# A fused attention and clustering kernel: pooling over two axes at once, an addition moved from VectorE to ScalarE, and other steps for reciprocals, statistics and projections

## The chip, the cores and the metric

The kernel runs on one core of a Trainium2 chip. The metric is the device time in microseconds of one launch over all 16 samples; lower is better.

## The reference

Two layers work on x of 16 samples x 384 channels x 1024 points (32 x 32), in float32, each on group-normalised input (32 groups) and each added to its input:

```python
x = x + _L0_conv_ref(_gn(x), ...)   # softmax attention: 12 heads of 32 channels over 1024 points, then a projection
x = x + _L1_conv_ref(_gn(x), ...)   # clustering: 8 heads of 48 channels, the image folded into 4 quadrants
...
centers = _adaptive_avg_pool(f, PROP, PROP)            # 16 centres of a quadrant, means of 4 x 4 points
sim = jax.nn.sigmoid(sim_beta + sim_alpha * jnp.einsum('bmc,bnc->bmn', cen_n, tok_n))
idx = jnp.argmax(sim, axis=1)                          # each point keeps its nearest centre alone
sim = sim * mask
agg = (jnp.einsum('bmn,bnc->bmc', sim, v2) + vc) / (sim.sum(-1, keepdims=True) + 1.0)
out = jnp.einsum('bmn,bmc->bnc', sim, agg)             # then a projection
```

## The kernel before, in words

**Windows and steps.** The program is written out by hand for five engines, which meet only in semaphores. Its unit is the window: the attention of one sample, with the clustering layer of the sample before it woven in. There is a first window, 14 in a hardware loop (two per iteration), a last one and a tail that has only clustering. A window has 48 steps S (`SPAN`); three groups of four heads take 16 steps each, and in each of these a step is one block of 128 keys for 512 queries.

**What a step does.** TensorE makes four score tiles of 128 x 512 (`scores`, L659), ScalarE exponentiates them (`weights`, L826), TensorE multiplies by the values of the step before (L674), and GpSimd adds the exponentials up (L1222) in two instructions of 128 x 1024. Each step has also four `max` items: a score tile computed ahead for the row maxima (L456), which VectorE reduces (L911).

**Items and their ring.** All else on TensorE is an item in a list per step (`window_work`, from `attention_work` and `layer1_work`): `qk` chunks of keys and queries (L463, table `QK_AT`), value tiles, denominators (`den`, L566), projections (`proj`), group statistics, and for each quadrant q of the clustering layer, at `NUM_AT` = 20, 26, 32, 38: features (`fa`, `fb`, `fc`, L616), similarities (`num`), aggregation (`agg`, L634) and output (`outa`, `outb`, read by VectorE at L1068). Items write four PSUM banks in turn. TensorE starts item i only when ScalarE or VectorE has freed item i - 4, so an engine that is late by more than the ring stops TensorE. A score tile needs the exponential of the tile three before it.

**Extras.** Work that needs no bank is put into steps by `vector_extras`, `scalar_extras` and `pool_extras`. VectorE runs one extra after each of its items, in order: reciprocals of the softmax denominators (`recip`, L1100, four of 128 x 128 per head group), statistics of the next sample's tiles (`stats`, L1106, on the tile `xc`, loaded by the sync engine at L410 and L426), pooling in two stages (`pool`, L1120, over rows of 4, then `pooled`, L1127, six small ones), and `similarity` in eight parts: minimum, add 1 (L1077), add 1 and compare (L1079), weigh (L1082), maximum (L1085), compare (L1087), reciprocal (L1089), multiply (L1091). The minimum is wanted because ScalarE leaves exp of the negated logit in `ch_a` (`sim_exp`, L819): the sigmoid is 1 / (1 + that). ScalarE has `norm0` (L799, the next sample normalised out of `xc` in halves; the tile is loaded again twice in between, L413 and L419), `pooled` (L806) and `xn1` (L815). GpSimd scales the attention output by the reciprocals (`scale`, L1185) and takes inverse roots (L1189, L1195, L1201, L1206).

The order on each engine is fixed by these tables; nothing is scheduled at run time.

## Time and profile before

| | |
|---|---|
| median of 3 runs | 5133.26 us (5128.05 to 5137.53) |
| profiled execution, its own time | 5130.83 us |
| its span, first to last instruction | 5129.0 us |
| mean granted TensorE clock | 0.971 |
| busy: TensorE | 4870.6 us (95%) |
| busy: VectorE | 3363.0 us (66%) |
| busy: ScalarE | 2391.5 us (47%) |
| busy: GpSimd | 3498.8 us (68%) |

Names of engines in the rows: PE is TensorE, PEld its weight loads, DVE VectorE, ACT ScalarE, POOL GpSimd, SPq the sync engine's queue. Lines are those of the kernel before. A step begins with its first score tile (L659); the windows of the loop begin 311 us and 315 us apart in turn. In rows of one window the eighth is used (its step 0 begins at 2202.9 us), and once the ninth (2515.6 us).

### The profile page before, as it was taken

Reading aid. Unit: us, or ns where it says so; the run is one execution under the profiler, and the core shown is the slowest. Engines: PE = TensorE matmul, PEld = TensorE weight load, DVE = VectorE, ACT = ScalarE, POOL = GpSimd, SP = SyncE. Lnnn points to the kernel's source line nnn. Section 1 sums busy time; section 2 is a strip of 40 time slices with the busy share of each in tenths; the row PEclk is TensorE's granted clock in tenths of the full one; section 3 lists DMA queues with packets and bytes.
Section 4 is the critical chain, followed back from the end, with each engine's and each line's share of the span. In section 5 each row is a group of like instructions: output and inputs, shape, how many; then the busy total and the mean of one; then the engine's idle time right before and its main releaser. Section 6 shows DMA issues by size and latency. Waiting matters only on the chain.

```text
span 5129.0 us, 84258 instructions
## 1 busy us (share of the span) xinstructions
PE 4870.6 (95%) x22265; PEld 2703.1 (53%) x22265; DVE 3363.0 (66%) x5895; ACT 2391.5 (47%) x4855; POOL 3498.8 (68%) x1556
## 2 busy tenths in 40 slices
PE   6999999999999999999999999999999999999987
PEld 3455555455554555545555555555555555555545
DVE  4767676676766666666666666666676576766753
ACT  2545444454544544445454454544545444454442
POOL 1887676677766676766767667667767676767671
PEclk8999999999999999999999999999999999999998
DMA  3221121212112121122111212112121211212100
GB/s 99 59 56 42 52 59 30 65 38 66 49 32 64 41 66 48 26 65 51 55 48 29 79 34 61 42 53 55 34 65 38 68 48 32 63 42 61 32 25 13
DMA packets 118530, 254.86 MB, mean 50 GB/s; under 512 B 35200, under 2 KB 39936, under 8 KB 118016
## 3 DMA queue, kind: packets, MB, share of 16 engines
q1 hardware_dynamic: 118016, 248.88, 18.6%
q8 instruction: 216, 3.54, 0.3%
q14 instruction: 298, 2.44, 0.2%
HBM read 71.01 MB, written 25.17 MB: 19 GB/s over the span
## 4 chain that ended last, share of the span: by engine, by line
PE 79%; DVE 9%; issue 6%; ACT 2%; SPq 1%; POOL 1%; DMA 1%; DVEq 0%; ACTq 0%; POOLq 0%
PE bank L674 13%; PE bank L456 12%; PE bank L659 12%; PE bank L463 10%; PE bank L610 5%; PE bank L588 5%; PE bank L469 5%; PE bank L616 3%; DVE mx L911 3%; PE bank L646 2%; PE bank L634 2%; PE bank L621 2%; PE bank L628 2%; PE bank L566 1%; PE bank L635 1%
## 5 line engine op out<-in xcount | busy, mean ns | idle before, releaser
L1222 POOL TENSOR_TENSOR psums<-psums,prob 128x1024 f32<-128x1024 f32 x1152 | 2701.4, 2369 | 623.9 <-ACT prob L826 616.7
L911 DVE TENSOR_REDUCE mx<-bank 128x1 f32<-128x512 f32 x3072 | 1988.8, 676 | 723.3 <-PE bank L456 676.6
L826 ACT ACTIVATE prob<-bank 128x512 f32<-128x512 f32 x3072 | 1626.0, 604 | 676.8 <-PE bank L659 592.9
L456 PE MATMUL bank<-ks,qs 96*128 96x512 f32 x3072 | 1388.7, 454 | 63.0 <-DVE mx L911 38.7
L659 PE MATMUL bank<-qs,ks 98*128 98x512 f32 x3072 | 1393.4, 454 | 39.2 <-ACT prob L826 31.5
L1222 POOL TENSOR_TENSOR psums<-prob 128x1024 f32<-128x1024 f32 x192 | 453.7, 2385 | 856.4 <-PE bank L566 776.3
L674 PE MATMUL bank<-prob,vt 128*32 128x512 f32 x6144 | 849.7, 626 | 0.0
L456 PEld LDWEIGHTS bank<-ks,qs 96*128 96x128 f32 x3072 | 595.1, 194 | 467.9 <-issue 167.3
L659 PEld LDWEIGHTS bank<-qs,ks 98*128 98x128 f32 x3072 | 590.3, 192 | 323.3 <-ACT prob L826 123.4
L463 PE MATMUL bank<-xn,wqkv 128*128 128x512 f32 x1152 | 552.0, 616 | 29.6 <-DVE mx L911 25.7
L463 PEld LDWEIGHTS bank<-xn,wqkv 128*128 128x128 f32 x1152 | 215.3, 196 | 322.0 <-issue 238.4
L1100 DVE RECIPROCAL rden<-rden 128x128 f32<-128x128 f32 x384 | 360.2, 939 | 20.3 <-ACT rden L765 19.3
L469 PE MATMUL bank<-wqkv,xn 128*128 128x256 f32 (+2 forms) x1488 | 315.8, 350 | 9.0 <-DVE mx L911 5.5
L616 PE MATMUL bank<-xn,wf 128*128 128x256 f32 x1152 | 293.7, 398 | 31.4 <-DVE xr L1068 15.5
L469 PEld LDWEIGHTS bank<-wqkv,xn 128*128 128x128 f32 x1488 | 235.8, 195 | 160.0 <-DVE mx L911 89.7
L610 PE MATMUL bank<-wv,xn 128*128 128x384 f32 x768 | 281.2, 504 | 0.0
L616 PEld LDWEIGHTS bank<-xn,wf 128*128 128x128 f32 x1152 | 218.0, 196 | 111.0 <-issue 54.5
L588 PE MATMUL bank<-ao,wproj 128*128 128x512 f32 x576 | 269.9, 606 | 0.0
L674 PEld LDWEIGHTS bank<-prob,vt 128*32 128x32 f32 x6144 | 122.5, 109 | 242.7 <-ACT prob L826 182.2
L781 ACT ACTIVATE sqt<-bank,cols 128x256 f32<-128x256 f32 x192 | 91.2, 475 | 301.3 <-PE bank L616 301.3
L1206 POOL TENSOR_TENSOR rn<-nsq,cst 128x16 f32<-128x16 f32 x64 | 185.9, 2905 | 45.5 <-DVE nsq L1040 45.5
L924 DVE TENSOR_TENSOR qst<-bank,qst 128x512 fp32r<-128x512 f32 x96 | 66.4, 691 | 219.3 <-ACT qst L758 198.1
(116 smaller groups left out, 3831.2 us busy)
## 6 DMA issues: line engine op xcount, KB each, us to landing
ks<-kst SPq DMA_DIRECT2D x576, 128.0 KB, 2.3
qs<-qst SPq DMA_DIRECT2D x1152, 64.0 KB, 2.0
xc<-x SPq DMA_DIRECT2D x75, 512.0 KB, 3.6
xr<-x SPq DMA_DIRECT2D x51, 512.0 KB, 4.6
y<-xr SPq DMA_DIRECT2D x48, 512.0 KB, 3.6
qs<-nmp SPq DMA_DIRECT2D x192, 8.0 KB, 1.9
wqkv<-qkv_t SPq DMA_DIRECT2D x1, 1728.0 KB, 10.3
cst<-consts SPq DMA_DIRECT2D x1, 604.5 KB, 6.5
```

Source lines behind the costliest of these rows:

```text
L456: return mm(out, qs[0:96, half_buf, h, qt * P:qt * P + P], ks[0:96, buf, h, kh * 512:kh * 512 + 512], start=True, stop=True)
L463: last = mm(out[:, :], wqkv[:, k, w0 + g * P:w0 + g * P + P], xn[:, k, n0:n0 + 512], start=(k == 0), stop=(k == KC - 1))
L469: last = mm(out[:, 0:c1 - c0], xn[:, k, t * P:t * P + P], wqkv[:, k, 2 * C + c0:2 * C + c1], start=(k == 0), stop=(k == KC - 1))
L588: last = mm(out[:, :], wproj[:, k, oc * P:oc * P + P], ao[:, k, half * 512:half * 512 + 512], start=(k == 0), stop=(k == KC - 1))
L610: last = mm(out[:, 0:C], xn1[:, k, hf * P:hf * P + P], wv[:, k, :], start=(k == 0), stop=(k == KC - 1))
L616: last = mm(out[:, 0:QT], wf[:, k, d * P:d * P + P], xn1[:, k, :], start=(k == 0), stop=(k == KC - 1))
L659: mm(score[(4 * S + h) % 3][:, :], ks[0:KROWS, win.ks(g), h, kb * P:kb * P + P], qs[0:KROWS, (2 * g + half) % 3, h, :], start=True, stop=T ...
L674: last = mm(obank[r, :], vt0[:, tkb, tg * P + 32 * h:tg * P + 32 * h + 32], prob[:, (2 * T + h // 2) % 6, (h % 2) * 512:(h % 2) * 512 + 51 ...
L826: nc.scalar.activation(prob[:, (2 * S + h // 2) % 6, (h % 2) * 512:(h % 2) * 512 + 512], score[(4 * S + h) % 3][:, :], ACT.Exp, scale=SCAL ...
L911: return v.tensor_reduce(mx[:, half, i, m % 2:m % 2 + 1], out[:, :], AX.X, ALU.max)
L1100: ins = v.reciprocal(r, r)
L1222: nc.gpsimd.tensor_tensor(psums[:, p, :], so_far, prob[:, (2 * S + p) % 6, :], ALU.add).then_inc(sum_done, 1)
```

## The change

- The addition of 1 to `ch_a` is taken out of `similarity` (both L1077 and the one inside L1079) and done by ScalarE: a second activation on the 128 x 256 tile, behind a semaphore wait for the exponential. `least` is dense now, the comparison is a plain `tensor_tensor`, and the reciprocal shares a part with the second maximum: six parts, three in each of two steps.
- Pooling is one `tensor_reduce` per channel chunk over two axes, 128 x 1024 to 128 x 64, at steps 8, 10 and 12. It leaves the result in `ft` in the image's order; ScalarE's `pooled` reorders it, in six activations of 32 columns instead of three of 64.
- Reciprocals go one to a step (n+1 to n+4) instead of two, and GpSimd's `scale` to n+5 instead of n+3, but for the head group whose denominators come at step 1; that of step 41 has 1, 2, 2, 3 for its reciprocals.
- `stats` goes from steps 10, 12, 14 to 4, 6, 14, into a buffer of its own (`st6c`), and the two loads of `xc` that go with it move ahead in the sync engine's order.
- `norm0` halves go from steps 20, 20, 21, 21, 22, 22 to 20, 20, 21, 22, 23, 23.
- `qk` chunks go from steps 11, 13 and 23 to 12, 15 and 24.

```diff
-QK_AT = {4: 3, 10: 0, 11: 1, 13: 2, 19: 3, 23: 0, 27: 1, 29: 2, 35: 3, 41: 0, 44: 1, 46: 2}
+QK_AT = {4: 3, 10: 0, 12: 1, 15: 2, 19: 3, 24: 0, 27: 1, 29: 2, 35: 3, 41: 0, 44: 1, 46: 2}
...
-        at[n + 1] += [("recip", (H, 0)), ("recip", (H, 1))]
-        at[n + 2] += [("recip", (H, 2)), ("recip", (H, 3))]
+        for i, later in enumerate((1, 1, 2, 2) if H == 5 else (1, 2, 2, 3) if H == 4 else (1, 2, 3, 4)):
+            at[n + later].append(("recip", (H, i)))
     if kind in ("first", "full"):
-        for c, n in enumerate((10, 12, 14)):
+        for c, n in enumerate((4, 6, 14)):
             at[n].append(("stats", c))
...
-        at[9] += [("moments1", 0), ("pool", 0), ("pool", 1)]
-        at[10] += [("shift1", 0), ("pool", 2)]
-        at[11] += [("pooled", 0), ("pooled", 1), ("pooled", 2)]
+        at[8].append(("pool", 0))
+        at[9].append(("moments1", 0))
+        at[10] += [("shift1", 0), ("pool", 1)]
+        at[12].append(("pool", 2))
...
-            at[n + 2] += [("sim", (q, i)) for i in range(4)]
-            at[n + 3] += [("sim", (q, i)) for i in range(4, 8)]
+            at[n + 2] += [("sim", (q, i)) for i in range(3)]
+            at[n + 3] += [("sim", (q, i)) for i in range(3, 6)]
...
-        for k, n in ((2, 20), (0, 21), (1, 22)):
-            at[n] += [("norm0", (k, 0)), ("norm0", (k, 1))]
+        for k, half, n in ((2, 0, 20), (2, 1, 20), (0, 0, 21), (0, 1, 22), (1, 0, 23), (1, 1, 23)):
+            at[n].append(("norm0", (k, half)))
...
-        at[n + 3].append(("scale", H))
+        at[n + (5 if H < 5 else 3)].append(("scale", H))
...
+                    if g == 0 and win.ahead:
+                        sp.wait_ge(stat_done, win.count(KC, 1))
+                        sp.dma_start(xc[:, :], x[after, P:2 * P, :]).then_inc(x_in, 16)
                     if win.attends:
                         sp.wait_ge(freed_dve, win.freed(win.number(("nm", 1), g))[1])
                         maxima((2 * g + 1) % 3)
+                    if g == 0 and win.ahead:
+                        sp.wait_ge(stat_done, win.count(KC, 2))
+                        sp.dma_start(xc[:, :], x[after, 2 * P:3 * P, :]).then_inc(x_in, 16)
...
-                    if g == 0 and win.ahead:
-                        for k in (1, 2):
-                            sp.wait_ge(stat_done, win.count(KC, k))
-                            sp.dma_start(xc[:, :], x[after, k * P:k * P + P, :]).then_inc(x_in, 16)
...
                         for k in range(KC):
-                            ins = nc.scalar.activation(pxs[:, k, :], pxs[:, k, :], ACT.Identity,
-                                                       bias=sc1[:, k, 1:2], scale=scp[:, k:k + 1])
+                            for f1 in range(2):
+                                half = slice(32 * f1, 32 * f1 + 32)
+                                ins = nc.scalar.activation(pxs[:, k, half].rearrange("p (f w h) -> p f w h", f=2, w=4),
+                                                           ft[:, k, half].rearrange("p (w f h) -> p f w h", w=4, f=2),
+                                                           ACT.Identity, bias=sc1[:, k, 1:2], scale=scp[:, k:k + 1])
...
-                        nc.scalar.activation(ch_a, ch_a, ACT.Exp, bias=nbeta, scale=nalpha).then_inc(sexp_ready, 1)
+                        nc.scalar.activation(ch_a, ch_a, ACT.Exp, bias=nbeta, scale=nalpha).then_inc(sexp, 1)
+                        act.wait_ge(sexp, win.count1(QUADS, a + 1))
+                        nc.scalar.activation(ch_a, ch_a, ACT.Identity, bias=ones[:, 0:1]).then_inc(sexp_ready, 1)
...
                     elif i == 1:
-                        link(v.tensor_scalar(least, least, 1.0, None, ALU.add))
+                        link(v.tensor_tensor(hmview(simm), hmview(ch_a), over_centres(least), ALU.is_equal))
                     elif i == 2:
-                        link(v.scalar_tensor_tensor(out=hmview(simm), in0=hmview(ch_a), scalar=1.0, in1=over_centres(least),
-                                                    op0=ALU.add, op1=ALU.is_equal))
-                    elif i == 3:
                         link(v.tensor_tensor(hmview(simm), hmview(simm),
                                              first_w.unsqueeze(1).to_broadcast((P, 2 * HEADS1, CENT)), ALU.mult))
+                    elif i == 3:
+                        v.reciprocal(share, least).then_inc(chain, 1)
+                        linked[0] += 1
+                        link(v.tensor_reduce(mw[:, :], hmview(simm), AX.X, ALU.max))
...
                     elif kind == "pool":
-                        ins = v.tensor_reduce(pool1[:, a, :], xr[:, a, :].rearrange("p (n i) -> p n i", i=4), AX.X, ALU.add)
...
+                        ins = v.tensor_reduce(ft[:, a, 0:64].rearrange("p (w x) -> p w x", w=8),
+                                              xr[:, a, :].rearrange("p (w i x j) -> p w x i j", w=8, i=4, j=4), AX.XY, ALU.add)
```

How the change moves instructions on VectorE, at three places of a window in the loop. In the rows `rden` are the denominators, `mx` the row maxima, `xc` the next sample's tile; REGISTER_ALU are waits' counts.

Step 10, before, from the first maximum's extra on:

```order
L1098 REGISTER_ALU
L1100 RECIPROCAL rden<-rden 128x128
L1001 REGISTER_ALU
L911 TENSOR_REDUCE mx<-bank 128x1
L1100 RECIPROCAL rden<-rden 128x128
L1001 REGISTER_ALU
L911 TENSOR_REDUCE mx<-bank 128x1
L1104 REGISTER_ALU
L1106 BN_STATS st<-xc 128x6 x2
L999 REGISTER_ALU
L923 TENSOR_TENSOR kst<-bank,kst 128x512
```

and in the change:

```order
L1104 REGISTER_ALU
L1106 RECIPROCAL rden<-rden 128x128
L1010 REGISTER_ALU
L920 TENSOR_REDUCE mx<-bank 128x1
L1123 REGISTER_ALU
L916 TENSOR_SCALAR gst<-gst 32x1
L1010 REGISTER_ALU
L920 TENSOR_REDUCE mx<-bank 128x1
L1126 TENSOR_REDUCE ft<-xr 128x64
L1008 REGISTER_ALU
L932 TENSOR_TENSOR kst<-bank,kst 128x512
```

The second reciprocal and the statistics have left the step; the group shift (`gst`), which waits for GpSimd, and a pooling have come ahead of the keys' low part.

Step 22, the first part of quadrant 0's similarity, before:

```order
L911 TENSOR_REDUCE mx<-bank 128x1
L1077 TENSOR_SCALAR least<-least 128x16
L887 REGISTER_ALU
L1001 REGISTER_ALU
L911 TENSOR_REDUCE mx<-bank 128x1
L1079 SCALAR_TENSOR_TENSOR simm<-ch_a,least 128x256
L887 REGISTER_ALU
L1001 REGISTER_ALU
L911 TENSOR_REDUCE mx<-bank 128x1
L1082 TENSOR_TENSOR simm<-simm,cst 128x256
```

and in the change:

```order
L920 TENSOR_REDUCE mx<-bank 128x1
L1086 TENSOR_TENSOR simm<-ch_a,least 128x256
L896 REGISTER_ALU
L1010 REGISTER_ALU
L920 TENSOR_REDUCE mx<-bank 128x1
L1088 TENSOR_TENSOR simm<-simm,cst 128x256
```

The TENSOR_SCALAR is gone, and the comparison stands one maximum earlier.

Step 28, quadrant 1's similarity beside quadrant 0's output (`xr`), before:

```order
L1075 TENSOR_REDUCE least<-ch_a 128x16
L887 REGISTER_ALU
L1001 REGISTER_ALU
L911 TENSOR_REDUCE mx<-bank 128x1
L1077 TENSOR_SCALAR least<-least 128x16
L887 REGISTER_ALU
L1001 REGISTER_ALU
L911 TENSOR_REDUCE mx<-bank 128x1
L1079 SCALAR_TENSOR_TENSOR simm<-ch_a,least 128x256
L887 REGISTER_ALU
L1001 REGISTER_ALU
L1068 SCALAR_TENSOR_TENSOR xr<-bank,cols,xr 128x16x16 x2
```

and in the change:

```order
L1106 RECIPROCAL rden<-rden 128x128
L1010 REGISTER_ALU
L920 TENSOR_REDUCE mx<-bank 128x1
L1084 TENSOR_REDUCE least<-ch_a 128x16
L896 REGISTER_ALU
L1010 REGISTER_ALU
L920 TENSOR_REDUCE mx<-bank 128x1
L1086 TENSOR_TENSOR simm<-ch_a,least 128x256
L896 REGISTER_ALU
L1010 REGISTER_ALU
L1077 SCALAR_TENSOR_TENSOR xr<-bank,cols,xr 128x16x16 x2
```

A reciprocal has come in ahead, and the comparison is still the last extra before the output is read.

## Rows read from the trace of the kernel before

**Rows 1.** The page: busy time by engine, and the chain by engine.

```profile
PE 4870.6 (95%) x22265; PEld 2703.1 (53%) x22265; DVE 3363.0 (66%) x5895; ACT 2391.5 (47%) x4855; POOL 3498.8 (68%) x1556
...
PE 79%; DVE 9%; issue 6%; ACT 2%; SPq 1%; POOL 1%; DMA 1%; DVEq 0%; ACTq 0%; POOLq 0%
```

**Rows 2.** Stretches: stretch, length, busy by engine, clock, DMA; loop, then steps 9-13.

```profile
326.90:4709.60 4382.70, 4231.73 (x19518) 2359.01 (x19517) 2937.04 (x5152) 2089.48 (x4256) 3061.71 (x1359) 0.98 0.19 50
...
378.27:411.79 33.52, 30.17 (x139) 14.80 (x137) 29.22 (x58) 14.19 (x29) 23.17 (x12) 0.95 0.18 48
...
sum 482.86, PE 437.13 PEld 212.34 DVE 409.49 ACT 199.22 POOL 327.79; mean PE 31.22 PEld 15.17 DVE 29.25 ACT 14.23 POOL 23.41
```

**Rows 3.** Stretches, steps 22-23: the loop's first window, and the sum over all 14.

```profile
460.45:475.84 15.39, 13.27 (x58) 7.30 (x56) 14.45 (x19) 9.23 (x19) 14.02 (x7) 1.00 0.12 37
...
sum 240.20, PE 204.96 PEld 110.59 DVE 195.32 ACT 129.30 POOL 197.78; mean PE 14.64 PEld 7.90 DVE 13.95 ACT 9.24 POOL 14.13
```

**Rows 4.** Stretches, steps 28-29: the sum over the loop's 14 windows.

```profile
sum 247.75, PE 209.89 PEld 121.14 DVE 211.52 ACT 98.33 POOL 165.90; mean PE 14.99 PEld 8.65 DVE 15.11 ACT 7.02 POOL 11.85
```

**Rows 5.** Waits of TensorE by releaser: total us, times, longest us.

```profile
PE bank L456 <- DVE mx L911: 38.7, 60, 4.3
...
PE bank L463 <- DVE mx L911: 25.7, 29, 0.9
...
PE bank L616 <- DVE xr L1068: 15.5, 14, 1.1
...
PE bank L456 <- ACT ft L782: 10.3, 14, 1.4
```

**Rows 6.** Groups of instructions by form: busy us, mean ns | idle before.

```profile
L1100 DVE RECIPROCAL rden<-rden 128x128 f32<-128x128 f32 x384 | 360.2, 939 | 20.3 <-ACT rden L765 19.3
...
L1077 DVE TENSOR_SCALAR least<-least 128x16 f32<-128x16 f32 x64 | 109.2, 1706 | 0.1
...
L1120 DVE TENSOR_REDUCE ft<-xr 128x256 f32<-128x1024 f32 x48 | 58.1, 1212 | 0.5
...
L1106 DVE BATCH_NORM_STATS2 st<-xc 128x6 f32<-128x512 f32 x90 | 57.3, 679 | 0.0
...
L1079 DVE SCALAR_TENSOR_TENSOR simm<-ch_a,least 128x256 f32<-128x256 f32 x64 | 46.3, 723 | 0.2
...
L819 ACT ACTIVATE ch_a<-ch_a,cols 128x256 f32<-128x256 f32 x64 | 38.8, 606 | 3.9 <-DVE ch_a L1056 3.9
...
L1127 DVE TENSOR_REDUCE pxs<-ft 128x32 f32<-128x128 f32 x96 | 32.5, 381 | 0.0
```

**Rows 7.** Timelines of four engines, steps 21-23: start, us, what [idle before].

```profile
2343.30 4.14 DVE L1077 TENSOR_SCALAR least<-least 128x16 f32<-128x16 f32 x1
...
2349.32 2.42 DVE L1082 TENSOR_TENSOR simm<-simm,cst 128x256 f32<-128x256 f32 x1
...
2342.47 0.49 PE L659 MATMUL bank<-qs,ks 98*128 98x512 f32 x1 [0.46 <-ACT prob L826]
...
2346.45 0.82 ACT L799 ACTIVATE xn<-xc,sc 128x512 f32<-128x512 f32 x1 [3.54 <-DMA xc<-x]
...
2340.37 7.04 POOL L1222 TENSOR_TENSOR psums<-psums,prob 128x1024 f32<-128x1024 f32 x3
```

**Rows 8.** Timelines of VectorE and GpSimd, step 28.

```profile
2386.86 1.15 DVE L1077 TENSOR_SCALAR least<-least 128x16 f32<-128x16 f32 x1
...
2388.74 1.82 DVE L1079 SCALAR_TENSOR_TENSOR simm<-ch_a,least 128x256 f32<-128x256 f32 x1
...
2385.62 4.66 POOL L1222 TENSOR_TENSOR psums<-psums,prob 128x1024 f32<-128x1024 f32 x2 [1.40 <-ACT prob L826]
```

**Rows 9.** Load of `xc` in the ninth window; median to landing; VectorE's maxima in step 4.

```profile
2534.38 0.36 SPq L410 DMA_DIRECT2D xc<-x  x1
...
xc<-x SPq DMA_DIRECT2D x75, 512.0 KB, 3.6
...
2539.07 1.87 DVE L911 TENSOR_REDUCE mx<-bank 128x1 f32<-128x512 f32 x3
```

More of the change, by code:

```diff
@@ L107 @@
          for kind, flat in FLAT.items()}
-CHAIN_FULL = 45
+CHAIN_FULL = 40
 def vector_extras(kind):
@@ L338, in conv_kernel @@
         rn_ready = sem("rn_ready")
+        sexp = sem("sexp")
         sexp_ready = sem("sexp_ready")
@@ L1105, in extra @@
                         for half in range(2):
-                            ins = v.bn_stats(st6[:, a, half, :], xc[:, half * 512:half * 512 + 512])
+                            ins = v.bn_stats(st6c[:, a, half, :], xc[:, half * 512:half * 512 + 512])
                         ins.then_inc(stat_done, 1)
```

19 lines of the change are left out of this document (4 added, 15 removed).

## The prediction

> **What bounds the kernel now.** I read first the page: TensorE is busy 95% of the span, the others 47 to 68%, and the chain that ended last runs 79% through TensorE and 9% through VectorE [rows 1]. So the time is TensorE's work, plus the places where it stops, plus what a lower clock costs. A change that takes no work from TensorE, as this one, can only win back the last two. I looked for them by stretches. In the 14 windows of the loop TensorE is idle 4382.7 - 4231.7 = 151.0 us, 10.8 per window [rows 2]. Three places hold most of it: steps 9 to 13 with 482.9 - 437.1 = 45.7 us [rows 2], steps 22 and 23 with 240.2 - 205.0 = 35.2 us [rows 3], steps 28 and 29 with 247.8 - 209.9 = 37.9 us [rows 4]; together 118.8 of the 151. VectorE is busy 29.25 of 34.5 us, 13.95 of 17.2 and 15.11 of 17.7 there [rows 2 to 4], against 67% over the loop [rows 2]. The waits say the same: TensorE stops for a bank that VectorE frees late (L911, L1068), and in step 23 once per window for ScalarE (L782) [rows 5].
>
> **The clock** is the second price. In steps 9 to 13 it is granted at 0.95 with TensorE busy 30.17 us, so 30.17 x 0.95 = 28.7 us at full clock; 14 such are 401, and the sum shows 437.1: 36 us are lost to stretches at 1.2 GHz [rows 2]. In steps 22 and 23 the window at 1.00 has 13.27 us, 14 of them 186, against 205.0: 19 us [rows 3].
>
> **What makes VectorE late.** In step 22 the addition of 16 numbers (L1077) takes 4.14 us and ends at 2347.44, where three additions of GpSimd end at 2347.41; L1082 then takes 2.42 [rows 7]. In step 28 L1077 takes 1.15 us; L1079, begun at 2388.74, ends at 2390.56, where GpSimd ends at 2390.28 [rows 8]. So these instructions stand still while GpSimd runs. L1077 is 1.71 us in the mean, L1079 0.72 [rows 6]. In steps 9 to 11 it is bulk: poolings, reciprocals in pairs and statistics one behind the other. In step 23 ScalarE has waited 3.54 us for the second load of `xc` [rows 7], and with it all behind it in its queue.
>
> **The sum, per part, over the loop.**
>
> Steps 9 to 13. VectorE loses 3 x 1.21 + 6 x 0.38 of pooling and 4 x 0.68 of statistics, 8.6 us [rows 6]; it gains two of the new poolings, the third being in step 8. The new one is not in the trace: from below the old first stage, which reads the same 1024 elements in 1.21; from above 1024 at the pace of the second stage (381 ns for 128), 3.05 us. I take 1.21, same instruction and same elements read. So 29.25 - 8.6 + 2.4 = 23.0 us, against 28.7 of TensorE at full clock, of which one query chunk goes to step 15. Reciprocals only spread. In step 10 a reciprocal, a shift that waits for GpSimd's root, and a pooling still follow one another, so I leave one stop of the longest size of that wait, 0.9 us [rows 5], per window: 45.7 - 12.6 = 33 us won.
>
> Its clock. The drops come among these stops; if the stops go, I give back four fifths of the 36: 29 us (bounds 0 and 36). Of the 19 of steps 22 and 23, one half, since ScalarE's wait stays: 9 (bounds 0 and 19).
>
> Steps 22 and 23. VectorE loses L1077, 4.14 us; the comparison starts earlier instead, and may stand until GpSimd ends: 0.4 to 2.4 us (L1079's mean less its stops; L1082) [rows 6, 7]. I take about 1, as L1079's mean. `norm0`'s third load has a step more to land, which ends most of the 3.54. ScalarE's added pass costs 0.61 [rows 6] and a wait for its own result, 0.1 to 0.6, say 0.2; half a `norm0`, 0.82 [rows 7], leaves step 21 for it, so the stop of 0.46 us in step 22 [rows 7] stays. I leave that and one of 0.9: 14 x 1.36 = 19; 35 - 19 = 16 won.
>
> Steps 28 and 29. I expect step 28 as it is: the comparison now comes where L1077 was, still inside GpSimd's second addition, and ends with it, at the same moment as L1079 now; `outa` waits behind it, and TensorE behind that (15.5 us in 14 waits for L1068 [rows 5]). A reciprocal (0.94) comes in ahead of it, but in the shade of the stop. In step 29 the blocked comparison stands one maximum later, so the query chunk's bank is free before it: of the 29 waits of L463, 14 are here, 14 x 0.87 = 12 us won [rows 5]. Bounds 0 and 38.
>
> Elsewhere. Statistics of 1.4 us each in steps 4 and 6 and a pooling in step 8, in steps outside the three stretches, where only 32 us of idle time is left in the whole loop (151.0 - 118.8): nothing; without that cover up to 3 x 1.4 us per window. Steps 34 to 36: 2 us. The last window has the same stops, once: 6 us. ScalarE gets 4 x 0.8 us and three more small activations per window, under 5 us on an engine at 48% [rows 2]: nothing outside step 21. `scale` (GpSimd) moves into steps where its queue has slack until the next denominators: nothing. The sync engine's loads of `xc` now stand ahead of `maxima` and of the queries' stacking, which have a step or more to spare: nothing. In the tail VectorE's shorter pooling and ScalarE's longer sigmoid cancel within 2 us.
>
> Sum: 33 + 29 + 9 + 16 + 12 + 2 + 6 = 107 us. The profiled execution took 5130.8 us, 2.4 under the median of the runs; 5131 - 107 = **5024 us**.
>
> **The port, by the Trainium skill.** The Trainium skill, SBUF — State Buffer, section "Who interferes with whom", says that a VectorE instruction with two inputs in SBUF, not only one in a two-port mode, is locked out while a GpSimd instruction reads SBUF. By that, replacing a `tensor_scalar` by a `tensor_tensor` moves the wait to the comparison and does not end it. It is the first rival. The trace agrees: L1082 and L1079 end 0.3 us after GpSimd [rows 7, 8].
>
> **Rivals.**
> 1. *The stop moves to the comparison.* It and the weighing behind it are each held 2.4 us in step 22 and steps 22 and 23 win nothing, nor their clock. For it: L1082 is held so now [rows 7]. Against: L1077 stood through two of GpSimd's instructions, the others through one. 107 - 16 - 9 - 2 = 80 won: 5051 us. Chance 0.12.
> 2. *The clock does not come back*, as it falls also elsewhere (0.98 over the loop [rows 2]). 107 - 38 - 3 = 66: 5065 us. Chance 0.16.
> 3. *The two-axis pooling is slow*, 3.05 us: 3.7 us more in steps 10 and 12, and steps 9 to 13 win neither idle time nor clock: 107 - 33 - 29 - 4 = 41: 5090 us. Chance 0.07.
> 4. *More than forecast*: no stop left in steps 9 to 13 and 22 to 23, and the clock full: 46 + 35 + 36 + 19 + 12 + 2 + 10 = 160: 4971 us. Chance 0.10.
> 5. *Slower: VectorE waits for the tile of the next sample in step 4.* The load is issued at 2534.38 and lands 3.6 us later, at 2538.0; the statistics come after the first maximum of 2539.07, at 2539.7: 1.7 us to spare [rows 9]. If it came later, all maxima behind would wait, and TensorE after some 3 us of ring. To eat 107 us, 7 per window, it would have to land 7 + 1.7 + 3 = 12 us late. At 16 us late: 15 x 11.3 = 170 - 107: 5194 us. Against: 75 loads with a median of 3.6 [rows 9]. Chance 0.04.
> 6. *No difference*: the moved items make as many stops as they end, in steps 12, 15 and 24: 5131 us. Chance 0.04.
>
> **The numbers.** The forecast has 0.47; its own range is 4995 to 5050. To hold eight times in ten the range takes in rivals 1 and 2 and part of 3 and 4: 4978 to 5080 us. A measurement of this kernel can tell about 0.2%, 10 us. All but rivals 5 and 6 are faster by more: faster 0.93, same 0.03, slower 0.04.
>
> **What would show it.** Steps 9 to 13 of a window: under 30 us, clock 1.00, pooling at 1.2 us. Steps 22 and 23: no VectorE instruction over 2.5 us, ScalarE's wait for `xc` under 1 us. Step 28: TensorE still idle some 1.7 us; step 29 none. It would be wrong if TensorE's idle time in the loop stayed over 110 us, if the comparison stood through two of GpSimd's instructions, or if new waits stood in steps 4, 10, 12 or 24.

## The result and the profile after

The changed kernel takes 4961.04 us in the median of 4 runs (4960.66 to 4972.41), against 5135.22 us for the kernel before on the same chip: a ratio of 0.9671, 95% interval 0.9655 to 0.9687, 3.3% faster. The forecast was 5024 us with a range of 4978 to 5080: the sign was right, the size too small by 63 us, and the time lies 17 us below the range. The profiled execution took 4961.3 us, 169.5 less than that of before, where 107 were forecast.

The page after: busy time by engine, and the chain by engine.

```profile
PE 4780.1 (96%) x22265; PEld 2685.5 (54%) x22265; DVE 3297.1 (66%) x5735; ACT 2434.4 (49%) x4967; POOL 3512.8 (71%) x1556
...
PE 85%; DVE 5%; issue 4%; ACT 3%; SPq 1%; POOL 1%; DMA 0%; ACTq 0%; DVEq 0%; POOLq 0%
```

Stretches after (as [rows 2 to 4]): the loop; then of the ninth window steps 9 to 13, 22 and 23, 28, 29; then the sums over the loop's 14 windows of steps 9 to 13, 22 and 23, 28 and 29.

```profile
329.59:4552.26 4222.67, 4144.59 (x19518) 2343.94 (x19517) 2879.09 (x5012) 2126.93 (x4354) 3075.35 (x1359) 0.99 0.20 52
...
2492.01:2518.03 26.02, 25.37 (x132) 13.42 (x131) 22.92 (x45) 14.12 (x31) 21.57 (x10) 1.00 0.09 22
2568.89:2579.79 10.90, 10.59 (x51) 6.52 (x50) 10.26 (x17) 9.08 (x19) 10.59 (x6) 1.00 0.18 51
2609.26:2618.80 9.54, 7.73 (x36) 4.84 (x35) 7.91 (x12) 3.39 (x7) 5.58 (x3) 1.00 0.01 2
2618.80:2625.81 7.01, 7.00 (x32) 3.88 (x30) 6.28 (x12) 3.63 (x8) 4.65 (x2) 1.00 0.00 1
...
sum 364.23, PE 354.94 PEld 188.03 DVE 320.97 ACT 197.83 POOL 302.41; mean PE 25.35 PEld 13.43 DVE 22.93 ACT 14.13 POOL 21.60
...
sum 152.47, PE 148.18 PEld 91.24 DVE 143.46 ACT 127.05 POOL 148.08; mean PE 10.58 PEld 6.52 DVE 10.25 ACT 9.07 POOL 10.58
...
sum 231.83, PE 206.23 PEld 122.30 DVE 198.75 ACT 98.33 POOL 143.38; mean PE 14.73 PEld 8.74 DVE 14.20 ACT 7.02 POOL 10.24
```

The first column is the stretch, then its length and each engine's busy time; length less PE is TensorE's idle time. The loop is 160.0 us shorter. TensorE's idle time in it fell from 151.0 to 78.1 us: in steps 9 to 13 from 45.7 to 9.3, in 22 and 23 from 35.2 to 4.3, in 28 and 29 from 37.9 to 25.6, and there step 28 keeps its 1.81 us while step 29 has none. TensorE's busy times of the first two stretches can't be set against those of before, because query projections left them; their clock can: 1.00.

TensorE's waits after (total us, times, longest us), to set beside [rows 5]:

```profile
PE bank L663 <- ACT prob L835: 26.8, 25, 5.2
PE bank L620 <- DVE xr L1077: 25.9, 16, 3.3
...
PE bank L460 <- DVE mx L920: 21.4, 22, 6.4
```

The wait of the score tiles for ScalarE's features (10.3 us) is gone, that of the query projections (25.7) too; that of step 28 for the output, L620 for `xr`, grew from 15.5 to 25.9, as the other half of that stop, which had been a wait for a maximum, fell to it.

Timelines after, of VectorE, GpSimd and ScalarE in step 22, then of VectorE, GpSimd and TensorE in step 28 (start, us, what, [idle before]):

```profile
2572.12 0.94 DVE L1086 TENSOR_TENSOR simm<-ch_a,least 128x256 f32<-128x256 f32 x1
...
2573.79 1.76 DVE L1088 TENSOR_TENSOR simm<-simm,cst 128x256 f32<-128x256 f32 x1
...
2570.41 7.40 POOL L1222 TENSOR_TENSOR psums<-psums,prob 128x1024 f32<-128x1024 f32 x3 [0.32 <-ACT prob L835]
...
2577.03 0.83 ACT L803 ACTIVATE xn<-xc,sc 128x512 f32<-128x512 f32 x1
...
2614.23 2.30 DVE L1086 TENSOR_TENSOR simm<-ch_a,least 128x256 f32<-128x256 f32 x1
...
2611.59 4.67 POOL L1222 TENSOR_TENSOR psums<-psums,prob 128x1024 f32<-128x1024 f32 x2 [1.42 <-ACT prob L835]
...
2617.59 1.56 PE L620 MATMUL bank<-xn,wf 128*128 128x256 f32 x6 [1.59 <-DVE xr L1077]
```

Where L1077 stood 4.14 us [rows 7], the comparison takes 0.94, in the midst of three additions of GpSimd that follow one another without a gap. ScalarE's pass over `xc` in step 23 has no wait before it. In step 28 the comparison ends at 2616.53, where GpSimd's second addition ends at 2616.26, and TensorE waits behind it.

**The clock.** Added up from the records of the granted clock, TensorE spent 191.3 us of the loop at 1.2 GHz before (75.1 of it in step 10, 6.8 in step 13, 41.0 in step 23, 41.0 in step 0, 27.4 in steps 18 and 31), and 51.2 after (34.1 in step 0, 17.1 in steps 18, 31 and 37). Each such microsecond costs half of itself where TensorE is busy, as two rows of group 3 show below: 140 fewer are some 70 us. The largest stop that is left is in step 0, 2.0 us per window before and 2.1 after; the change doesn't touch it, and two thirds of the time that is left at 1.2 GHz stand there.

### The profile page after: what moved, and what is told of

The parts are those of the page before. It is cut to its first block, busy times and chain, and to the rows that moved or that the text cites. A ratio compares the mean times of both kernels' runs of the same rounds, so it can differ in the third digit from the quotient of the medians.

```text
span 4959.5 us, 84135 instructions
## 1 busy us (share of the span) xinstructions
PE 4780.1 (96%) x22265; PEld 2685.5 (54%) x22265; DVE 3297.1 (66%) x5735; ACT 2434.4 (49%) x4967; POOL 3512.8 (71%) x1556
## 3 DMA queue, kind: packets, MB, share of 16 engines
q8 instruction: 216, 3.54, 0.3%
## 4 chain that ended last, share of the span: by engine, by line
PE 85%; DVE 5%; issue 4%; ACT 3%; SPq 1%; POOL 1%; DMA 0%; ACTq 0%; DVEq 0%; POOLq 0%
PE bank L460 14%; PE bank L678 13%; PE bank L663 13%; PE bank L467 10%; PE bank L473 6%; PE bank L614 5%; PE bank L592 5%; PE bank L620 4%; PE bank L650 2%; DVE mx L920 2%; PE bank L638 2%; PE bank L625 2%; PE bank L570 1%; PE bank L654 1%; PE bank L632 1%
## 5 line engine op out<-in xcount | busy, mean ns | idle before, releaser
L663 PE MATMUL bank<-qs,ks 98*128 98x512 f32 x3072 | 1374.3, 448 | 35.4 <-ACT prob L835 26.8
L460 PE MATMUL bank<-ks,qs 96*128 96x512 f32 x3072 | 1378.7, 451 | 27.6 <-DVE mx L920 21.4
L678 PE MATMUL bank<-prob,vt 128*32 128x512 f32 x6144 | 828.3, 611 | 0.0
L460 PEld LDWEIGHTS bank<-ks,qs 96*128 96x128 f32 x3072 | 590.9, 192 | 399.0 <-issue 141.8
L663 PEld LDWEIGHTS bank<-qs,ks 98*128 98x128 f32 x3072 | 586.3, 191 | 309.0 <-ACT prob L835 103.7
L620 PE MATMUL bank<-xn,wf 128*128 128x256 f32 x1152 | 283.8, 388 | 30.0 <-DVE xr L1077 25.9
L620 PEld LDWEIGHTS bank<-xn,wf 128*128 128x128 f32 x1152 | 213.0, 190 | 99.4 <-issue 38.1
L788 ACT ACTIVATE vt<-bank 128x384 f32<-128x384 f32 x128 | 63.0, 492 | 282.8 <-PE bank L614 282.8
```

The costliest lines, as they stand in the source:

```text
L460: return mm(out, qs[0:96, half_buf, h, qt * P:qt * P + P], ks[0:96, buf, h, kh * 512:kh * 512 + 512], start=True, stop=True)
L620: last = mm(out[:, 0:QT], wf[:, k, d * P:d * P + P], xn1[:, k, :], start=(k == 0), stop=(k == KC - 1))
L663: mm(score[(4 * S + h) % 3][:, :], ks[0:KROWS, win.ks(g), h, kb * P:kb * P + P], qs[0:KROWS, (2 * g + half) % 3, h, :], start=True, stop=T ...
L678: last = mm(obank[r, :], vt0[:, tkb, tg * P + 32 * h:tg * P + 32 * h + 32], prob[:, (2 * T + h // 2) % 6, (h % 2) * 512:(h % 2) * 512 + 51 ...
```

## The experiments

Eighteen kernels, in five groups. All are timed against the kernel before. "Stop" is TensorE's idle time per window of the loop, before matmuls that waited over 50 ns; "1.2 GHz" is the time at that clock, summed over the loop's 14 windows, in and just behind these steps. Half of it is its price. All of it comes from one profiled execution of each kernel: the same stop of 1.9 to 2.1 us in step 23 had 41 us at 1.2 GHz behind it before, 48 in e2, 14 in f1 and 58 in f2, so differences of 20 us in these columns prove nothing.

| kernel | ratio, 95% | stops 9-13 | 1.2 GHz 10-13 | stops 22-24 | 1.2 GHz 23-25 | stops 28-30 |
|---|---|---|---|---|---|---|
| before | 1 | 3.26 | 82 | 2.52 | 41 | 2.69 |
| similarity alone (e1) | 1.0006 (.9997-1.0016) | 3.36 | 75 | 2.26 | 44 | 2.88 |
| pooling operation alone (e2) | .9960 (.9946-.9974) | 2.70 | 75 | 2.45 | 48 | 2.69 |
| steps alone (e3) | .9904 (.9884-.9925) | 2.54 | 75 | 1.87 | 31 | 1.57 |
| all but similarity (e4) | .9754 (.9738-.9771) | .68 | 0 | 1.87 | 44 | 1.57 |
| after | .9671 (.9655-.9687) | .66 | 0 | .40 | 0 | 1.82 |

**1. The parts alone.** Each kernel is the one before with a part of the change, or the change without it. e1 has the addition on ScalarE and the six-part similarity; e2 the one-operation pooling, run where its two-stage fellow began, so that only the second stage leaves the table:

```diff
         at[9] += [("moments1", 0), ("pool", 0), ("pool", 1)]
         at[10] += [("shift1", 0), ("pool", 2)]
-        at[11] += [("pooled", 0), ("pooled", 1), ("pooled", 2)]
```

e3 has the new steps of reciprocals, `scale`, statistics with their loads, `norm0` and `qk`, with old pooling and similarity.

> The kernel before with the new similarity alone (addition on ScalarE, six parts); pooling and all steps as before. Theory A (each stop is local, and the clock returns where its stop goes): steps 22 to 23 lose about half of their 35 us of idle time, since ScalarE still waits there for the load of xc, steps 28 to 29 lose 12 us, steps 9 to 13 stay at 46 us and clock 0.90 to 0.95; with half of the 19 us of clock 35 to 45 us faster, ratio 0.991 to 0.993. Theory B (the lock on the port only moves to the comparison): under 12 us faster, ratio over 0.9975, and the comparison stands 2 us or more in step 22.

> The kernel before with the pooling in one operation alone (and ScalarE's reordering), at steps 9, 9 and 10. Theory A: VectorE loses 2.3 us of work per window in steps 9 to 11, which is less than the 3.3 us of stops there; 14 x 1.5 to 14 x 2.3 us of idle time and a third of the 36 us of clock, 30 to 45 us faster, ratio 0.991 to 0.994. Theory C (the clock is lost by any stop in these steps, so a part of the relief brings back none of it): 15 to 25 us faster, ratio 0.995 to 0.997, clock of steps 9 to 13 still 0.90 to 0.95.

> The kernel before with the other steps alone: query and key chunks, reciprocals and scale, statistics and their loads, halves of norm0; pooling in two stages at steps 9 to 11 and the old similarity. Theory A: steps 9 to 13 lose 2.7 us of statistics per window and one chunk, so 25 to 35 us of idle time and half or more of the 36 us of clock; in steps 22 to 23 the wait for xc goes (10 us) and the addition of 4 us stays: 55 to 80 us faster, ratio 0.984 to 0.989. Theory C: 35 to 50 us faster, clock of steps 9 to 13 still under 0.97.

> The changed kernel with the similarity of before (addition on VectorE, eight parts). Theory A: steps 9 to 13 as in the changed kernel (26.0 us, clock 1.00); steps 22 to 23 get a stop of 1 to 2 us back and steps 28 to 29 their 12 us: 30 to 50 us slower than the changed kernel, 5.0 ms, ratio to before 0.973 to 0.977. Theory B: within 12 us of the changed kernel, ratio 0.966 to 0.969.

Measured: nothing, 0.4% and 1.0% alone, 2.5% for all but the similarity, 3.3% together. So e1 went as its theory B and e2 as its theory C had it. e3 won less than its theory A said and lies at theory C. e4's ratio is that of its theory A, but the 12 us of steps 28 and 29 did not come back, as it said: that part was wrong. And the parts don't add: the similarity is worth nothing on the kernel before and 0.8% (.9754 to .9671) on the rest. In e1 the wait moved whole to the comparison, as rival 1 had it (VectorE, GpSimd):

```profile
2656.88 4.38 DVE L1080 TENSOR_TENSOR simm<-ch_a,least 128x256 f32<-128x256 f32 x1
...
2653.93 7.03 POOL L1222 TENSOR_TENSOR psums<-psums,prob 128x1024 f32<-128x1024 f32 x3
```

In e4 the stop stands in step 24: with eight parts the second comparison of the similarity begins only there, and is held 1.87 us; with six it is in step 23 and takes 1.20. Its step 24 in the ninth window:

```profile
2597.80:2610.81 13.01, 11.15 (x44) 5.29 (x42) 7.68 (x13) 3.95 (x8) 4.29 (x2) 0.87 0.22 52
```

**2. What ends the stops of steps 22 and 23.** The old trace showed two engines late at once: VectorE, held 4.14 us, and ScalarE, waiting 3.54 us for a tile [rows 7]. The parts at issue, on the kernel before:

```diff
-        at[n + 3].append(("scale", H))                               (e10, e11, e14)
+        at[n + (5 if H < 5 else 3)].append(("scale", H))
...
-        for k, n in ((2, 20), (0, 21), (1, 22)):                     (e13, e14)
-            at[n] += [("norm0", (k, 0)), ("norm0", (k, 1))]
+        for k, half, n in ((2, 0, 20), (2, 1, 20), (0, 0, 21), (0, 1, 22), (1, 0, 23), (1, 1, 23)):
+            at[n].append(("norm0", (k, half)))
```

e11 is e10 with e1's similarity, e6 the changed kernel with the old `norm0`.

> The kernel before with one edit: GpSimd's scale at n+5 instead of n+3 (step 22 instead of 20 for the denominators of step 17). Theory D (the 4.1 us of L1077 in step 22 is GpSimd's phase, set by scale in step 20, and not the instruction): in step 22 the addition takes under 2 us, the comparison or the weighing at most 2.4 us, steps 22 to 23 lose 10 to 20 us of idle time over the loop: 15 to 35 us faster, ratio 0.993 to 0.997. Theory E (the addition in its two-port form is what stands): L1077 still over 3.5 us, ratio within 0.002 of 1.

> The kernel before with the new similarity and scale at n+5. Theory D: the comparison, which took 4.4 us in step 22 with the similarity alone, takes under 2.4 us, and the pair is worth more than its parts, 20 to 50 us, ratio 0.990 to 0.996. Theory E: no better than the similarity alone, ratio 0.999 to 1.002.

> The kernel before with one thing of the change: the halves of norm0 at steps 20, 20, 21, 22, 23, 23 instead of two each at 20, 21, 22, so ScalarE's load of the second tile has longer to land. Theory A, two causes stand beside one another in steps 22 and 23 (VectorE held behind GpSimd 4.1 us, ScalarE waiting 3.5 us for the tile), so to end one wins little: VectorE's addition in step 22 still takes 4.1 us, the stop that TensorE makes for a maximum (now 19.7 us in the sum) stays or grows, the one for ScalarE goes, steps 22 and 23 keep over 25 of their 35 us of idle time, and the time is within 10 us of the kernel before (ratio .998 to 1.001). Theory B, ScalarE's wait alone makes the stops: idle time of the two steps under 12 us and the time 30 to 45 us shorter (ratio .991 to .994).

> The kernel before with two things of the change: the halves of norm0 spread over steps 20 to 23, and GpSimd's scaling two steps later, which alone took the addition of step 22 from 4.14 to 0.66 us and won no time. Theory A (two parallel causes): both are gone here, so the idle time of steps 22 and 23 falls from 35 to under 12 us, the stretches at 1.2 GHz of step 23 (41 us in 8 windows) go, and the time is 25 to 45 us shorter (ratio .991 to .995), which neither part does alone. Theory B (a third cause, the statistics and query projections in steps 19 to 24, holds them): the idle time stays over 25 us and the ratio is .998 to 1.002.

> The changed kernel with norm0's halves back at steps 20, 21, 22, two each. Theory A (two parallel causes, both needed): ScalarE waits again 2 to 3.5 us for the tile and TensorE for ScalarE; the idle time of steps 22 and 23 rises from 4.3 us to 20 to 35, with some time at 1.2 GHz in step 23, and the kernel is 20 to 45 us slower than the changed one, ratio against the kernel before .971 to .976. Theory B (the similarity's or VectorE's part alone made the win): within 8 us of the changed one, ratio .966 to .969.

| kernel | ratio, 95% | VectorE held in step 22 | ScalarE waits for `xc` | stops 22-24 | 1.2 GHz 23-25 |
|---|---|---|---|---|---|
| scale (e10) | 1.0012 (1.0002-1.0022) | no, L1077 0.66 us | yes | 2.47 | 61 |
| similarity, scale (e11) | 1.0021 (1.0011-1.0032) | no, 1.27 | yes | 2.30 | 51 |
| norm0 (e13) | 1.0037 (1.0024-1.0049) | yes, L1077 6.44 | no | 4.10 | 55 |
| norm0, scale (e14) | .9917 (.9898-.9935) | no, 0.68 | no | .23 | 17 |
| after with old norm0 (e6) | .9820 (.9802-.9838) | no, 0.93 | yes | 2.45 | 48 |

Either part alone wins nothing, both together 0.8%, as e14's theory A had it: two causes side by side, either of which makes the whole stop. e10 was to be 15 to 35 us faster and e11 20 to 50: of both, the theory of GpSimd's phase had the instruction right and the time wrong. e10 shows the second step into the place of the first in the waits, where the row for `ft` was 10.3 and that for the maximum 38.7 [rows 5]:

```profile
PE bank L456 <- DVE mx L911: 24.4, 49, 4.2
...
PE bank L456 <- ACT ft L782: 19.9, 14, 1.4
```

VectorE and ScalarE in steps 22 and 23, in e10, then VectorE in e13, where ScalarE has no wait for `xc`:

```profile
2663.48 0.66 DVE L1077 TENSOR_SCALAR least<-least 128x16 f32<-128x16 f32 x1
...
2667.48 0.81 ACT L799 ACTIVATE xn<-xc,sc 128x512 f32<-128x512 f32 x1 [4.41 <-DMA xc<-x]
...
2660.64 6.44 DVE L1077 TENSOR_SCALAR least<-least 128x16 f32<-128x16 f32 x1
```

My expectation for e13 missed on two sides: VectorE was held longer (6.44 us, not 4.1), and it was slower than before. e6 cost more than expected, 1.5% where 0.4 to 0.9% was: 29 us of stops in steps 22 and 23, 24 from the clock of step 23, and 19 from more falls of the clock in steps 31 and 37.

**3. GpSimd's phase.** e8 is the changed kernel with old reciprocals and old `scale`, f3 with the old reciprocals and the new `scale`; e15 and f4 are on e7 (below) and pair up reciprocals, those of heads 2 and 3 (head 3's two steps later) or those of head 2 alone:

```diff
-        for i, later in enumerate((1, 1, 2, 2) if H == 5 else (1, 2, 2, 3) if H == 4 else (1, 2, 3, 4)):
-            at[n + later].append(("recip", (H, i)))
+        at[n + 1] += [("recip", (H, 0)), ("recip", (H, 1))]          (e8, f3)
+        at[n + 2] += [("recip", (H, 2)), ("recip", (H, 3))]
...
+  ... enumerate((1, 1, 2, 2) if H in (2, 5) else (3, 3, 4, 4) if H == 3 else ...   (e15; f4 without H == 3)
```

> The changed kernel with the reciprocals back in pairs one and two steps after their denominator, and GpSimd's scaling back to three steps after it. Theory A (GpSimd's phase decides): the scaling runs again in steps 20 and 26, the comparison of step 22 stands through two of GpSimd's instructions, 4 us, TensorE stops in step 22 or 23 for 1.5 to 2.5 us per window with some time at 1.2 GHz; 25 to 50 us longer than the changed one, ratio .972 to .977. Theory B (the spread of reciprocals is only bulk): step 22 stays without a stop, step 10 gets one of 0.3 to 0.9 us; 5 to 15 us longer, ratio .968 to .970.

> The changed kernel with the reciprocals back in pairs one and two steps after their denominator, GpSimd's scaling left at five steps. With both of them back the comparison of step 22 stood 6.68 us and the kernel took a ratio of .9922. Theory A (GpSimd's scaling in step 21 delays its additions, which then follow one another without a gap, and that holds VectorE): here the comparison of step 22 takes under 1.3 us, steps 22 and 23 have under 0.6 us of idle time per window, and only what the pairs cost in steps 10 to 12 stays, 0.3 to 1.3 us per window; ratio .967 to .974. Theory B (the pairs themselves, as bulk in step 22 and as load on the ring, make the stop): step 22 and 23 keep over 2 us of idle time per window and the ratio is .985 to .993.

> The changed kernel with the comparison of quadrant 1 one place later (which alone gave a ratio of .9626), and with the reciprocals of head 2 at 1, 1, 2, 2 and those of head 3 at 3, 3, 4, 4 steps after their denominator, so that none comes between the comparison of step 22 to 24 or 28 and a maximum. If the small stops left in steps 22 and 28 to 30 (about 0.3, .2, .4 and .2 us per window) come from VectorE's queue, 5 to 12 us less than with the comparison alone: ratio .960 to .962. If they come from something else (GpSimd's pace, the banks), no difference: .9620 to .9645.

> The changed kernel with the comparison of quadrant 1 one place later, and only the reciprocals of head 2 at 1, 1, 2, 2 steps after their denominator. Moving those of head 2 and of head 3 together cost 51 us against the comparison alone (ratio .9727 against .9626): the comparison of quadrant 2 in step 34 then stood 1.98 us instead of 0.59 and new stops came in steps 29 and 34, with the clock lower in step 37. Theory A (head 3's did that, its reciprocals and so GpSimd's scaling came later): here steps 29 and 34 are clean and the ratio is .960 to .964. Theory B (head 2's did it): stops stay in 29 or 34 and the ratio is .968 to .974.

| kernel | ratio, 95% | comparison in step 22 | stops 9-13 | 1.2 GHz 10-13 | stops 22-24 | stops 28-30 |
|---|---|---|---|---|---|---|
| e8 | .9922 (.9899-.9946) | 6.68 us | 1.62 | 31 | 4.11 | 2.87 |
| f3 | .9815 (.9799-.9832) | 1.28 | 1.63 | 75 | .39 | 2.87 |
| e15 | .9727 (.9707-.9747) | .94 | .66 | 0 | .39 | 1.16 |
| f4 | .9633 (.9614-.9651) | .96 | .66 | 0 | .40 | 1.15 |

e8 gives back 2.5 of the 3.3%, some 130 us where its theory A said 25 to 50. Its step 22, VectorE, then GpSimd twice:

```profile
2638.54 6.68 DVE L1086 TENSOR_TENSOR simm<-ch_a,least 128x256 f32<-128x256 f32 x1
...
2634.36 1.28 POOL L1185 TENSOR_TENSOR ao<-ao,rden 128x512 f32<-128x512 f32 x1
2635.59 9.34 POOL L1222 TENSOR_TENSOR psums<-psums,prob 128x1024 f32<-128x1024 f32 x4
```

The comparison ends at 2645.22, 0.29 us after the fourth addition (2644.93). The scaling has put off the additions, so four follow one another without a gap, and VectorE stands until the last is over. The run without a gap is not enough to hold it so long: in the changed kernel's step 22 three additions follow one another too, and VectorE comes in at the end of the one in progress. What goes with the long hold in the traces is the moment at which VectorE begins. In the seven kernels with the old `scale` whose first similarity instruction stood (before, e1, e2, e8, e13, f1, f2) it began 1.8 us before the end of the addition in progress, and it stood through two or three additions in 95 of 98 windows of the loop; in the other thirteen it began 0.3 to 1.0 us before that end and passed at it, always. So the place of `scale` acts by shifting GpSimd against VectorE. f3 leaves `scale` late and the comparison is at 1.28 us again: so the place of GpSimd's scaling is worth 4.11 - .39 = 3.72 us of stop per window here, 52 us over 14 windows, and the 65 us at 1.2 GHz of step 23 (the two kernels differ by less, 55 us, in part since f3 has 44 us more at 1.2 GHz in step 12). The pairs cost something else, in two places. An engine runs one extra behind each item, and with two reciprocals in step 10 the second pooling slips to step 11, ahead of the other two reciprocals; the maxima behind these are late, TensorE stops 1.26 us in step 12, and in 10 of 14 windows the clock falls there. Two of f3's fourteen step 12, with and without the fall:

```profile
700.54:712.71 12.17, 10.90 (x30) 4.93 (x28) 6.96 (x13) 2.63 (x5) 7.99 (x4) 0.62 0.01 2
...
2551.41:2559.19 7.78, 6.52 (x29) 3.14 (x28) 6.86 (x13) 2.52 (x5) 7.78 (x4) 1.00 0.01 3
```

(The first is the one with the fall: clock 0.62, so 4.6 us lost of 12.17, and TensorE is busy 4.4 us longer.) The other place is step 29, where the stop of before is back. Step 29 of the ninth window, in f3 and in e3, which has the old similarity and the spread reciprocals:

```profile
2664.55:2672.70 8.15, 7.28 (x31) 3.80 (x30) 7.00 (x10) 3.62 (x8) 4.84 (x2) 1.00 0.01 2
...
2676.63:2683.66 7.03, 6.99 (x31) 3.80 (x30) 6.42 (x14) 3.62 (x8) 4.67 (x2) 1.00 0.01 2
```

The stop of 0.87 us stands there in every kernel with the pairs, e1 and f3 among them, and in none that has the reciprocals of the change and the comparison of step 28 in its place. So it is the reciprocal at the head of step 29 that ends it, worth 12 us, and not the new similarity. f3's ratio lies between what the two theories had: the mechanism of A, at a price that A didn't expect. e15 was to be faster than e7 and was slower by about 1%: with head 3's first reciprocal gone from step 34 the comparison of quadrant 2 comes 1.4 us earlier in that step, soon after a GpSimd addition has begun, and ahead of the output that TensorE waits for; it took 1.98 us instead of 0.59, TensorE stopped 1.86 us per window there, and 27 us at 1.2 GHz stood in step 37. f4, without head 3's, equals e7 within the intervals: step 34 is clean, as its theory A had it, but step 29 is not (1.15 us against 0.36 in e7), so head 2's in steps 28 to 30 won nothing.

**4. Steps 9 to 13.** f1 and f2 are the kernel before with the new pooling in its new steps, f2 with the statistics and their loads for steps 4 and 6 too; e12 is the changed kernel with e2's steps for the pooling; e5 the changed kernel with `QK_AT` as before.

```diff
-        at[9] += [("moments1", 0), ("pool", 0), ("pool", 1)]
-        at[10] += [("shift1", 0), ("pool", 2)]
-        at[11] += [("pooled", 0), ("pooled", 1), ("pooled", 2)]
+        at[8].append(("pool", 0))                                    (f1, f2; e12 the reverse)
+        at[9].append(("moments1", 0))
+        at[10] += [("shift1", 0), ("pool", 1)]
+        at[12].append(("pool", 2))
...
-        for c, n in enumerate((10, 12, 14)):                         (f2)
+        for c, n in enumerate((4, 6, 14)):
```

> The kernel before with the pooling in one operation and at its new steps 8, 10 and 12; group statistics, query projections, reciprocals and similarity as before. Theory P (the poolings ahead of the group statistics of step 9 alone make the stop there, and that stop makes the stretches at 1.2 GHz of step 10): the idle time of step 9 falls from 1.2 us per window to about 0.4, the 75 us at 1.2 GHz of step 10 go, and the time is 50 to 75 us shorter (ratio .985 to .990), although step 10 still has a statistics and two reciprocals. Theory Q (VectorE's sum of work in steps 9 to 13 is the cause): only 8 x 0.4 us and two poolings are gone, stops stay in steps 10 to 12 with part of the 1.2 GHz, and the ratio is .992 to .996, as with the one-operation pooling at the old steps (.9960).

> The kernel before with the one-operation pooling at steps 8, 10 and 12 (which alone gave .9885 and took the stop of step 9 and the clock of step 10 away) and the group statistics moved from steps 10 and 12 to 4 and 6. Theory A (what is left in steps 10 to 13, two stops of 1.1 and 0.9 us per window, comes from VectorE's bulk there, so 2.8 us less of it ends them): idle time of steps 9 to 13 from 34 us to under 18, no new stop in steps 4 and 6, 12 to 30 us less, ratio .982 to .986. Theory B (the stops come from the query projections of steps 11 and 13, whose bank waits for one late maximum): no change, ratio .987 to .990.

> The changed kernel with its one-operation poolings at the old steps 9, 9 and 10. Theory A/C (the clock falls in step 10 because TensorE has stood in step 9): steps 9 to 10 get a stop of 1.2 us back and in the 14 windows of the loop the clock falls again in step 10, 75 us at 1.2 GHz: 14 x 0.9 + 37 = 45 to 60 us slower than the changed kernel, ratio 0.976 to 0.979. If the clock does not depend on that stop: 12 to 18 us slower, ratio 0.969 to 0.971.

> The changed kernel with the query projections back at steps 11, 13 and 23 (now 12, 15 and 24). Each is 0.66 us of TensorE and one of VectorE's rescued banks more in a step. Theory A (they matter, as part of the load of these steps): stops of 0.3 to 0.9 us per window come back in steps 11, 13 and 23, the time is 8 to 25 us longer than the changed kernel's, ratio .969 to .973. Theory B (a mere shift): within 5 us of the changed one, ratio .966 to .968.

| kernel | ratio, 95% | stop 9 | stops 10-13 | 1.2 GHz 10-13 | 1.2 GHz 18 |
|---|---|---|---|---|---|
| f1 | .9885 (.9858-.9912) | .37 | 2.03 | 10 | 0 |
| f2 | .9831 (.9814-.9847) | .37 | .83 | 0 | 3 |
| e12 | .9822 (.9805-.9838) | 1.23 | .60 | 65 | 31 |
| e5 | .9723 (.9706-.9740) | .36 | 1.16 | 3 | 24 |

The place of the poolings is a large part: the new pooling in its new places gives 1.15% (f1), at the old place 0.4% (e2), so 0.75% by the place on the kernel before, and 1.5% when the place is taken from the changed kernel (e12), more than expected there, in part because e12 also has 24 us more at 1.2 GHz in steps 18 and 19. f1's four runs spread over 5049 to 5084 us and the profiled one is the lowest, so its columns show it at its best. Steps 9 and then 10 of the ninth window, in e12:

```profile
2520.40:2526.93 6.53, 5.30 (x37) 2.75 (x35) 6.34 (x15) 2.94 (x6) 2.76 (x2) 1.00 0.35 82
2526.93:2535.00 8.07, 7.66 (x22) 3.12 (x20) 6.20 (x11) 2.28 (x4) 7.12 (x4) 0.58 0.00 0
```

and in f1:

```profile
2541.55:2547.16 5.61, 5.25 (x38) 2.76 (x36) 5.41 (x14) 2.84 (x6) 1.83 (x1) 1.00 0.41 95
2547.16:2552.90 5.74, 5.74 (x25) 2.84 (x23) 5.34 (x10) 2.20 (x6) 5.35 (x4) 1.00 0.00 0
```

Two poolings in step 9 stop TensorE for 1.2 us, and step 10 then runs at 0.58. All nine kernels with that stop have 65 to 85 us at 1.2 GHz in step 10, all eleven without it have none there. f1 and f2 went as their theories P and A had it. The statistics (f2) end the stop of step 13 and part of that of 11. e5's ratio is as its theory A had it, but 17 of its 27 us are clock, half of that in steps 18 and 19, where no stop is near. My expectation took a `qk` chunk for 0.66 us of TensorE; it is six matmuls of 0.59 us that begin 0.43 us apart, about 2.2 us with what runs beside them (step 11 with a chunk 6.21 us, without 4.01), and the stop came in step 13 alone.

**5. The stop of step 28.** One empty place ahead of quadrant 1's comparison, so that it comes after the output is read:

```diff
-            at[n + 2] += [("sim", (q, i)) for i in range(3)]
+            at[n + 2] += [("sim", (q, 0))] + [("none", 0)] * (q == 1) + [("sim", (q, 1)), ("sim", (q, 2))]
```

> The changed kernel with one empty place in step 28: quadrant 1's comparison comes after quadrant 0's output (two of its instructions) instead of before it. If the stop of 1.82 us in step 28 is the output queued behind a comparison that waits for GpSimd, TensorE's idle time there falls from 25.6 us over the loop to under 5, and the kernel gets 20 to 28 us faster than the changed one: 0.961 to 0.964 of the kernel before. If it is TensorE's own output (L1077 late by its data), nothing moves: 0.967.

It takes 4935.68 us (4932.78 to 4938.64), a ratio of .9626 (.9610 to .9642), some 25 us under the changed kernel and with f4 the fastest of all. Its steps 28 and 29:

```profile
2597.33:2605.02 7.69, 7.47 (x36) 4.94 (x35) 6.21 (x10) 3.38 (x7) 5.61 (x3) 1.00 0.00 0
2605.02:2612.61 7.59, 7.23 (x31) 3.72 (x30) 7.10 (x12) 3.75 (x9) 4.68 (x2) 1.00 0.01 2
...
2602.31 0.86 DVE L1077 SCALAR_TENSOR_TENSOR xr<-bank,cols,xr 128x256 f32<-128x256 f32 x2
2603.09 1.53 DVE L1086 TENSOR_TENSOR simm<-ch_a,least 128x256 f32<-128x256 f32 x1
```

The comparison is held still (1.53 us), but behind it TensorE stops only 0.22 us in step 28: 1.05 us less stop per window in steps 28 to 30, 15 us, and no clock fall is left in the loop outside steps 0 and 1. Steps 28 and 29 keep 8 us of idle time over the loop, where under 5 was expected.

## Why the prediction was too small

| term | forecast | measured |
|---|---|---|
| steps 9 to 13, idle | 33 | 36 |
| steps 28 and 29, idle | 12 | 12 |
| clock, steps 9 to 13 | 29 | 41 |
| clock, steps 22 and 23 | 9 | 20 |
| steps 22 and 23, idle | 16 | 31 |
| clock, elsewhere in the loop | 0 | 9 |
| TensorE's busy time at full clock | 0 | 17 |
| last window and tail | 6 | 12 |
| rest (steps 34 to 36, others, first window) | 2 | -9 |
| sum | 107 | 169 |

Of the 62 us that the sum lacks, 32 are clock, 17 TensorE's busy time, which the sum put at nothing, 15 the idle time of steps 22 and 23, and 9 the idle time of steps 9 to 13 and the end of the program; the rest took 11 back. In size the result is that of rival 4, 4971 us, which had a chance of 0.10.

**Right.** The places of the stops; VectorE's 23.0 us in steps 9 to 13 (22.93); the pooling at its lower bound (1.20 to 1.22 us; rival 3 is out); step 28 unchanged, for the reason given, which e7 confirms; step 29 won, by the reciprocal that puts the blocked comparison one maximum later, which e3 and f3 confirm; `xc` in step 4 in time (rival 5 is out).

**Steps 22 and 23, the step that failed.** The comparison did take about 1 us. But I credited the change of instruction, and wrote that moving `scale` costs nothing since GpSimd's queue has slack. It was the reverse: e1 has the new instruction and keeps the 4.4 us; e8 has it with the old scaling and stands 6.7 us. Rival 1 was a true mechanism, and the moved `scale` is what kept it away. I also took VectorE's and ScalarE's lateness as two stops that add; e10, e13 and e14 show them as parallel. With both gone nothing makes the 0.9 us stop that I left standing.

**"Reciprocals only spread"** failed too: the pairs cost 1.5% of the changed kernel (f3), since they push a pooling out of its step and bring the stop of step 29 back.

**The clock was mis-sized.** I read the price from one window's mean (0.95 in steps 9 to 13), and 36 us as a bound; the sum of the records gives 82 us at 1.2 GHz, so 41. And I gave back four fifths and a half. With no stop before them the falls of steps 10 and 23 went wholly. Rival 2 is out. The 9 us elsewhere (steps 0, 18, 31, 37) had no term, and are within what one kernel's traces differ by from another's.

**Busy time wasn't in the sum.** At full clock a step that had stops is busy longer: step 11, before, with 1.33 us of idle time, and the same items in e5, without:

```profile
2582.68:2590.71 8.03, 6.70 (x29) 3.23 (x28) 7.23 (x12) 2.95 (x6) 4.67 (x2) 1.00 0.07 29
...
2515.22:2521.43 6.21, 6.21 (x29) 3.15 (x28) 4.52 (x8) 2.96 (x6) 6.21 (x4) 1.00 0.01 3
```

29 matmuls take 6.70 us, and 6.21 when fed without a stop: 0.5 us per window, 7 us in all. Step 23 has about as much (8.88 less 1.46 for its clock, against 7.00 in e5: 0.4). That is 13 of the 17 us. In part it is idle time by another name: in an unbroken stretch a matmul begins before the one ahead has ended (in step 29 after, L460 and L663 take 0.40 us each and begin 0.23 us apart), and behind a stop it can't. The 12 us of the last window and the tail are 6 of idle time, as forecast, and up to 6 of clock: 56 us at 1.2 GHz there before, 44 after.

**Open.** Why VectorE got in between two of GpSimd's additions after (0.94 us, the next addition at 2572.74 with no gap before it) and not in e8 or e1 is not settled: the traces show that the long holds go with a beginning 1.8 us before the end of the addition in progress, not why. Nor why stops of like length differ: 1.8 us in step 28 brought no fall of the clock in steps 28 to 30, 1.9 us in step 24 (e4) did in 13 of 14 windows, 1.1 us in step 11 (f1) in none. The falls of step 18 come and go without a stop near them.

## What to carry to other kernels

Where two engines are late in the same stretch, neither alone is worth its idle time: expect nothing from one, all from both, and test both together before either is dropped. How long an instruction is held by another engine can turn on phase: ask what has shifted that engine's queue, expect other moves to shift it back, and place the holdable instruction where nothing waits behind it. Count the price of a stop in three parts, idle time, the clock behind it and slower work around it: here 73, 70 and 17 us, so the idle time was under half.
